# One running sum per query block in the attention, and one program for the scan and the last expert stage

## The chip, the cores and the metric

The kernel runs on one core of one Trainium2 chip. Its time is device time in microseconds (us) from launch to end. The engines are called PE (matrix products), DVE (VectorE), ACT (ScalarE), POOL (GpSimd) and SP (SyncE, which issues most transfers). Each has its own instruction stream and they meet only at semaphores.

## The reference, cut to what matters

Two layers work on an input of 4 batches of 1024 tokens of 128 values, float32:

```
h = layernorm(x) * (1 + ca) + sa
x = x + ga * attention(h)          # 16 query heads, 4 key heads, causal, 64 wide, rotary
h = layernorm(x) * (1 + cb) + sb
x = x + gb * experts0(h)           # 8 experts, best 2 per token, weighted
h = layernorm(x) * (1 + ca') + sa'
x = x + ga' * selective_scan(h)    # h_t = a_t * h_(t-1) + b_t u_t, state of 16 per channel
h = layernorm(x) * (1 + cb') + sb'
for k in 0, 1:                     # first and second choice of each token
    rows of an expert in token order, at most 512 of them (capacity)
    y_k = gelu(rows @ w1[e]) @ w2[e]; scattered back to the tokens
x = x + gb' * (y_0 * p_0 + y_1 * p_1 + bias)
```

The softmax of the attention divides each row of `probs @ v` by the row's sum of `probs`.

## The kernel before

**Stages.** The kernel runs four programs one after the other, each a `Block` in which every engine gets its stream: the attention (to about 1050 us of the trace), the first expert layer (to about 1290), the selective scan (to about 1600), and the last expert stage. At the end of a block all engines meet before the next block starts: in the trace these are the instructions of line 3087 (a drain of each engine and semaphore events).

**Attention.** It works through 16 groups (4 batches by 4 key heads), one every 59.35 us. In a group, query block `qb` (128 queries of 4 heads) meets key blocks `kb` = 0 to `qb`; each pair is a unit, 36 of them. For a unit PE makes the scores (step `s2`, L722 and L723), ACT the exponential into one of 9 `prob` tiles (L937), POOL zeroes what lies above the diagonal when `kb` = `qb` (L974), and PE adds `prob @ v` into `ps_o` (step `pv`, L739). For the row sums POOL adds the `prob` tiles of a run of units into one of two `acc` tiles (L986 for the first two, L989 for each further one), and PE then multiplies that `acc` by ones into `ps_l` (step `sum`, L751). `RUNS` says which units make a run. The units come in batches (`BATCHES`); query blocks 6 and 7 are cut into two batches each (units 0 to 3, and the rest), and in this kernel each of these parts is a run of its own, with an `acc` and a product with ones of its own, so that a group has 10 runs, 9 of more than one unit. `ps_l` gathers both products. After the last unit of an odd query block ACT takes the inverse (L941, L945) and DVE scales (L863).

The order of all steps of all engines is written by `attention_plan`, which gives each step a place in units of a group. Beside the second pass of a group it weaves in the first pass of the next one (`s1`: L708 on PE, L850 on DVE, a row maximum) and the rotation of the one after it (`rot`: L690 on PE, L824 and L825 on DVE, L958 on POOL; `join_rot` and `split` follow). `spread` places the units by weights; a group of late steps weighs 0.45 for each `pv` or `sum` in it, and 0.3. Engines run their steps in this order and wait only on semaphores.

**Scan.** Per batch 16 groups of 8 channels: DVE forms the input and scans (L2697, L2705, L2711), POOL multiplies the states by C (`hc`, L3025), PE folds the 16 states (L2676). Of the last group POOL does the first half of `hc` and DVE the other (L2831). Around that `scan_plan` weaves the routing of earlier batches to the last experts: output projection, norm (`rstd3`, `dev3`, `norm3`), router scores, `choose` (best expert, L1129 to L1154), `prob` (ACT, L2933 and L2937), `weigh` (L1160 to L1166), `count` and `place` (the slot of a token at its expert, to L1198), and `send`: for each of a batch's 8 tiles POOL issues one indirect DMA that scatters 128 rows to `slots_in[0]` (L1273). Sends of batch 0 stand in the scan of later batches; those of batches 1, 2 and 3 stand after its end, batch 2's after `prob` and `weigh` of that batch. Then DVE places the second choice (L1234 to L1268). SP loads the last experts' weights at the end of the scan: `w1` in two halves (L3083) and `w2` (L3085, into the tile `da`). ACT and DVE split `w1` in a high and a low part (`w_hi` L304, `w_lo` L313).

**Last stage.** POOL sends the second choices (32 indirect DMAs, L1273), then for each of 16 rounds (8 experts, both choices) scatters the 4 result tiles to the tokens (64 indirect DMAs, L3275). SP fetches the 512 rows of a round (`fetch`, L3285; each waits until all sends of its choice have landed, four rounds ahead), PE turns them (L3139) and multiplies (L3151 to L3153, L3165), ACT takes the gelu (L3262), DVE weighs the results (L3211). When all results of a choice have been scattered, SP reads them back (L3303), DVE adds them to `x` (L3224), and SP stores the output.

## Time and profile before

| what | value |
|---|---|
| median of 3 runs | 1750.59 us (1746.41 to 1750.97) |
| the profiled execution | 1751.08 us, of which the span from first to last instruction 1749.2 |
| mean granted PE clock | 0.924 of full |
| busy, share of the span | PE 85%, DVE 69%, POOL 67%, weight loads of PE 59%, ACT 46% |
| attention, a full group | 59.35 us, clock 1.00 |
| sends after the scan, and the meeting of the engines | 1563 to 1605.66 us |
| last stage, to the last scatter | 1605.66 to 1732.17 us |
| reading back and storing | 1732.17 to 1749.2 us |

The span is one profiled execution. A share of busy time is a mean over stages that have different limits, so the stages are read one by one below. An engine's idle time just before an instruction is given with what ended it; "issue" there means that nothing the profile shows was waited for.

### The profile page before, as it was taken

How to read it: one execution, taken by the hardware profiler on the slowest of the kernel's cores; microseconds unless marked ns; L12 is line 12 of the kernel's file. 1: busy time of each engine (PE TensorE's matmuls, PEld its weight loads, DVE VectorE, ACT ScalarE, POOL GpSimd, SP SyncE). 2: the span in 40 equal slices, each digit the busy share in tenths (PEclk: the TensorE clock that was granted, in tenths of full speed). 3: DMA queues.
4: the chain of work that ended last, by engine and by line, in shares of the span. 5: the costliest groups of instructions: out<-in, count | busy, mean ns of one | idle time of the engine just before them, and what ended most of it. 6: DMA issues, size and time to landing. Idle time of an engine off the chain costs nothing. (4 is left out here: it accounts for less than half of the span.)

```text
span 1749.2 us, 26907 instructions
## 1 busy us (share of the span) xinstructions
PE 1484.5 (85%) x8683; PEld 1027.8 (59%) x8683; DVE 1211.5 (69%) x2820; ACT 796.6 (46%) x1384; POOL 1176.0 (67%) x1037
## 2 busy tenths in 40 slices
PE   4799899999999999999999998999976646444993
PEld 3466566766666766666766657888853222223993
DVE  6976766666776576676576613666479998995774
ACT  2245445345544345444344543534466866532431
POOL 3377677577777577777577775465677675866774
PEclk7799999999999999999999999999988868675997
DMA  6253343333332212231222103024475544542335
GB/s 181 63 108 75 78 82 74 85 73 85 73 88 64 57 37 49 62 73 37 49 57 54 37 13 90 10 65 116 115 182 145 132 121 125 141 138 82 89 106 157
DMA packets 130897, 151.72 MB, mean 87 GB/s; under 512 B 15827, under 2 KB 88927, under 8 KB 130760
## 3 DMA queue, kind: packets, MB, share of 16 engines
q1 hardware_dynamic: 123592, 135.40, 32.8%
q0 software_dynamic: 7168, 14.62, 2.8%
q8 instruction: 71, 1.16, 0.3%
q14 instruction: 66, 0.54, 0.1%
HBM read 65.56 MB, written 34.21 MB: 57 GB/s over the span
## 5 line engine op out<-in xcount | busy, mean ns | idle before, releaser
L850 DVE CUSTOM_DVE_ANT_0 ring<-ring,mask 128x128 f32<-128x128 f32 (+7 forms) x512 | 384.1, 768 | 214.7 <-PE ring L708 213.7
L937 ACT ACTIVATE prob<-ring 128x512 f32<-128x512 f32 x576 | 317.3, 598 | 303.6 <-PE ring L723 300.2
L989 POOL TENSOR_TENSOR acc<-acc,prob 128x512 f32<-128x512 f32 x272 | 348.2, 1280 | 92.7 <-ACT prob L937 69.9
L708 PE MATMUL ring<-k,x 128*128 128x512 f32 (+3 forms) x768 | 246.9, 401 | 49.8 <-ACT prob L937 16.5
L739 PE MATMUL ps_o<-prob,v 128*64 128x256 f32 x2304 | 281.7, 386 | 1.1 <-issue 0.7
L722 PE MATMUL ring<-x,k 128*128 128x512 f32 x576 | 255.9, 444 | 5.9 <-ACT prob L937 5.2
L708 PEld LDWEIGHTS ring<-k,x 128*128 128x128 f32 x768 | 135.2, 195 | 157.4 <-issue 60.3
L723 PE MATMUL ring<-x,k 128*128 128x512 f32 x576 | 227.1, 394 | 0.0
L739 PEld LDWEIGHTS ps_o<-prob,v 128*64 128x64 f32 x2304 | 154.3, 137 | 102.7 <-issue 35.4
L986 POOL TENSOR_TENSOR acc<-prob 128x512 f32<-128x512 f32 x144 | 183.8, 1277 | 45.4 <-ACT prob L937 44.0
L3025 POOL TENSOR_TENSOR hc<-st,m_crep 128x1024 f32<-128x1024 f32 x64 | 149.6, 2340 | 81.0 <-DVE st L2711 70.9
L958 POOL TENSOR_TENSOR other<-other,sin 128x512 f32<-128x512 f32 x96 | 122.5, 1276 | 85.0 <-DVE ring L825 83.9
L722 PEld LDWEIGHTS ring<-x,k 128*128 128x128 f32 x576 | 108.2, 188 | 77.5 <-issue 35.0
L974 POOL TENSOR_SCALAR_AFFINE_SELECT prob<-prob 128x512 f32<-128x512 f32 x128 | 81.4, 636 | 64.6 <-ACT prob L937 64.5
L723 PEld LDWEIGHTS ring<-x,k 128*128 128x128 f32 x576 | 108.6, 189 | 20.1 <-issue 7.1
L751 PE MATMUL ps_l<-acc,v_one 128*64 128x256 f32 x576 | 87.6, 382 | 2.3 <-POOL acc L989 2.2
L2697 DVE TENSOR_TENSOR m_ps_bu<-x_rep,m_ps_b 128x512 f32<-128x512 f32 x128 | 82.5, 677 | 2.8 <-ACT m_ps_b L2981 2.7
L1273 POOL DMA_INDIRECT slots_in<-attn_t,f_slot x64 | 69.5, 1087 | 20.8 <-issue 17.5
L2711 DVE TENSOR_TENSOR_SCAN st<-da,st,m_ps_bu 128x512 f32<-128x512 f32 x64 | 81.4, 1271 | 0.1
L941 ACT ACTIVATE ps_l<-ps_l 128x512 f32<-128x512 f32 x64 | 37.2, 582 | 95.8 <-PE ps_l L751 95.8
L863 DVE TENSOR_TENSOR attn_t<-ps_o,inv_l 128x512 f32<-128x512 f32 x64 | 43.7, 683 | 49.6 <-ACT inv_l L945 49.6
L2705 DVE TENSOR_TENSOR_SCAN st<-da,m_ps_bu 128x512 f32<-128x512 f32 x64 | 76.4, 1194 | 0.1
(421 smaller groups left out, 2822.5 us busy)
## 6 DMA issues: line engine op xcount, KB each, us to landing
x<-other SPq DMA_DIRECT2D x256, 128.0 KB, 2.3
x_rep<-u_mem SPq DMA_DIRECT2D x64, 512.0 KB, 4.8
x<-rot SPq DMA_DIRECT2D x128, 128.0 KB, 2.4
sorted_in<-zeros SPq DMA_DIRECT2D x3, 1548.0 KB, 11.4
e_sorted<-sorted_in SPq DMA_DIRECT2D x18, 258.0 KB, 3.5
sorted_out<-e_hid SPq DMA_DIRECT2D x18, 256.0 KB, 2.4
slots_in<-zeros SPq DMA_DIRECT2D x2, 2192.0 KB, 15.2
c_rows<-slots_in SPq DMA_DIRECT2D x16, 274.0 KB, 3.1
```

What stands on the lines that cost most here:

```text
L708: mm = e.matmul(ps[:, c0:c1], x1[g % 2][:, h, qs], k1[g % 3][:, c0:c1], start=True, stop=True)
L722: e.matmul(banks(step, BANK), k1[g % 3][:, ks], x1[g % 2][:, :, qs], start=True, stop=False)
L723: e.matmul(banks(step, BANK), k2[g % 3][:, ks], x2[g % 2][:, :, qs], start=False, stop=True).then_inc(s2_pe.sem, 1)
L739: mm = e.matmul(ps_o[s * D:(s + 1) * D, qb % 2 * 2 * P:(qb % 2 + 1) * 2 * P], v[g % 2][:, kb, :], prob[i % NPROB][:, s * 2 * P:(s + 1) * 2 ...
L751: mm = e.matmul(ps_l[s * D:(s + 1) * D, qb % 2 * 2 * P:(qb % 2 + 1) * 2 * P], v_one[:, :], of[:, s * 2 * P:(s + 1) * 2 * P], start=run[0][ ...
L850: e.tensor_tensor_reduce(ps, ps, mask_1[:, SEQ - n:SEQ], 1.0, -3.0 * NEG, ALU.add, ALU.min, neg_m[g % 2][:, c, h, qb % QPC:qb % QPC + 1]). ...
L937: e.activation(prob[i % NPROB][:, :], banks(("s2",) + key, BANK), ACT.Exp, scale=-1.0).then_inc(s2_exp.sem, 1)
L958: e.tensor_tensor(other[i][:, :], other[i][:, :], sin[:, cc], ALU.mult).then_inc(rotated.sem, 1)
L986: e.tensor_tensor(total[:, :], first[:, :], tile[:, :], ALU.add).then_inc(summed.sem, 1)
L989: e.tensor_tensor(total[:, :], total[:, :], tile[:, :], ALU.add).then_inc(summed.sem, 1)
L2697: e.tensor_tensor(ps_bu[:, cc], x_rep[n % NX][:, cc], ps_b[:, cc], ALU.mult).then_inc(bu_dve.sem, 1)
L3025: e.tensor_tensor(hc[(b * NG + g) % NHC][:, over], st[r][:, over], crep[b % 2][:, over], ALU.mult).then_inc(hc_pool.sem, 1)
```

## The change

Attention: `runs` now makes one run for each query block, so that query blocks 6 and 7 are added up in one `acc` over both of their batches; the `sum` step is planned once, with the batch that holds the run's last unit. A group has 8 runs, 7 of more than one unit. `spread` sees two late steps fewer, so places shift slightly: among others `rot` steps 0, 2 and 3 come one unit's exponential earlier in the order, and some `s1` steps change places with `s2` steps.

Scan: of batch 1's sends, five are planned in the scan of batch 3, after groups 11 to 15; three stay behind it. `prob` of batch 2 moves ahead to the end of the scan, `weigh` of batch 2 directly behind its `place`.

Scan and last stage: the two functions return their engine streams instead of running them, and one block runs each engine's scan stream and then its last-stage stream. SP waits for the second choice's slots before its first fetch. The load of `w2` moves from the scan's end to behind the second fetch. Both weights lie in the input in the order in which the tiles hold them, so each partition reads one contiguous run (8 KB for a half of `w1`, 16 KB for `w2`) where it read runs of 2 KB and 512 B.

```diff
 def runs():
     out = []
-    for batch in BATCHES:
-        for qb in dict.fromkeys(qb for qb, _ in batch):
-            out.append([unit for unit in batch if unit[0] == qb])
+    for qb in range(NQB):
+        out.append([unit for batch in BATCHES for unit in batch if unit[0] == qb])
     return out
...
-            late += [("pv", g) + unit for unit in batch] + [("sum", g, n) for n in dict.fromkeys(RUN_OF[unit] for unit in batch)]
+            late += [("pv", g) + unit for unit in batch] + [("sum", g, RUN_OF[unit]) for unit in batch if unit == RUNS[RUN_OF[unit]][-1]]
...
+    plan.append(("prob", late))
     while pend:
         summed()
-    plan += [("send", late - 1, i) for i in range(TPB)]
-    plan += [("out", last, 0), ("out", last, 1), ("stats", last, 0), ("count", late), ("place", late), ("stats", last, 1), ("w_hi",), ("rstd3", last)]
-    plan += [("dev3", last), ("prob", late), ("weigh", late)]
+    plan += [("send", late - 1, i) for i in range(NG - 11, TPB)]
+    plan += [("out", last, 0), ("out", last, 1), ("stats", last, 0), ("count", late), ("place", late), ("weigh", late), ("stats", last, 1), ("w_hi",), ("rstd3", last)]
+    plan += [("dev3", last)]
     plan += [("send", late, i) for i in range(TPB)]
...
+    elif b == BATCH - 3:
+        for i in range(NG - 11):
+            steps.setdefault(27 + i, []).append(("send", b, i))
...
-                e.dma_start(to, a["w1_1"][half * E1 // 2:(half + 1) * E1 // 2, :, :].rearrange("e h f -> h e f")).then_inc(taken, 16)
-            e.wait_ge(scan_dve.sem, scan_dve.at[last])
-            e.dma_start(w2[:, :, :, :], a["w2_1"].rearrange("e (c f) n -> f e c n", f=P)).then_inc(w2_in, 16)
-
-        with nc.Block() as block:
...
+                e.dma_start(to, a["w1_1"][:, half * E1 // 2:(half + 1) * E1 // 2, :]).then_inc(taken, 16)
+
+        return vector, tensor, scalar, gpsimd, sync
...
+            e.wait_ge(second.slotted, 1)
             for n in range(NBUF - 1):
                 fetch(n)
+                if n == 1:
+                    e.dma_start(w2[:, :, :, :], a["w2_1"]).then_inc(consts_in[0], 16)
...
-        with nc.Block() as block:
...
+        return vector, tensor, scalar, gpsimd, sync
...
+        def gpsimd(e):
+            scan[3](e)
+            last[3](e)
...
+        with nc.Block() as block:
+            block.vector(vector)
+            block.tensor(tensor)
+            block.scalar(scalar)
+            block.gpsimd(gpsimd)
+            block.sync(sync)
```

## Rows read from the trace of the kernel before

**Rows 1.** Busy time by engine in two windows; columns PE, PEld, DVE, ACT, POOL, clock, DMA.
```profile
521.85:581.20 59.35, 57.91 (x336) 37.19 (x335) 41.60 (x98) 28.06 (x54) 45.48 (x41) 1.00 0.24 54
1605.66:1732.17 126.51, 111.91 (x768) 102.41 (x768) 88.35 (x193) 43.85 (x49) 97.56 (x96) 0.93 0.35 102
```

**Rows 2.** Timeline of PE in a group's end: start, us, instruction, idle before it.
```profile
570.66 1.95 PE L739 MATMUL ps_o<-prob,v 128*64 128x256 f32 x16
572.43 0.60 PE L751 MATMUL ps_l<-acc,v_one 128*64 128x256 f32 x4
572.97 0.74 PE L708 MATMUL ring<-k,x 128*128 128x512 f32 x2
577.25 0.60 PE L751 MATMUL ps_l<-acc,v_one 128*64 128x256 f32 x4
```

**Rows 3.** Groups of PE instructions by line, attention: busy, mean ns, idle, releaser.
```profile
L751 PE MATMUL ps_l<-acc,v_one 128*64 128x256 f32 x574 | 87.4, 382 | 2.3 <-POOL acc L989 2.2
```

**Rows 4.** Groups of POOL instructions by line, attention.
```profile
L989 POOL TENSOR_TENSOR acc<-acc,prob 128x512 f32<-128x512 f32 x272 | 348.2, 1280 | 92.7 <-ACT prob L937 69.9 <-POOL acc L986 0.9
```

**Rows 5.** Timeline of POOL at the end of the same group.
```profile
564.55 1.28 POOL L986 TENSOR_TENSOR acc<-prob 128x512 f32<-128x512 f32 x1 [1.86 <-ACT prob L937]
...
568.34 1.29 POOL L989 TENSOR_TENSOR acc<-acc,prob 128x512 f32<-128x512 f32 x1 [1.10 <-ACT prob L937]
...
574.87 0.64 POOL L974 TENSOR_SCALAR_AFFINE_SELECT prob<-prob 128x512 f32<-128x512 f32 x1 [1.34 <-ACT prob L937]
575.59 1.29 POOL L989 TENSOR_TENSOR acc<-acc,prob 128x512 f32<-128x512 f32 x1
```

**Rows 6.** Timeline of POOL from the scan of batch 3 to the end.
```profile
1501.03 1.01 POOL L1273 DMA_INDIRECT slots_in<-attn_t,f_slot  x1 [0.17 <-issue]
...
1555.86 2.35 POOL L3025 TENSOR_TENSOR hc<-st,m_crep 128x1024 f32<-128x1024 f32 x1 [1.12 <-DVE st L2711]
1559.34 3.57 POOL L3025 TENSOR_TENSOR hc<-st,m_crep 128x1024 f32<-128x1024 f32 x2 [1.13 <-DVE st L2711]
...
1575.63 5.82 POOL L1273 DMA_INDIRECT slots_in<-attn_t,f_slot  x1 [2.39 <-DVE attn_t L1166]
...
1599.65 0.97 POOL L1273 DMA_INDIRECT slots_in<-attn_t,f_slot  x1 [0.30 <-issue]
1604.85 0.17 POOL L3266 MEMSET c_limits<- 128x4 f32 x3 [4.23 <-POOLq L3087]
1605.66 0.97 POOL L1273 DMA_INDIRECT slots_in<-attn_t,f_slot  x1 [0.64 <-issue]
...
1731.20 0.97 POOL L3275 DMA_INDIRECT by_token<-c_res,c_goal  x1 [0.30 <-issue]
```

**Rows 7.** Timeline of DVE after the scan and at the last result.
```profile
1570.00 0.17 DVE L1198 TENSOR_TENSOR f_slot<-f_late,f_base 128x8 int32<-128x8 f32 x1
...
1575.71 4.89 DVE L313 TENSOR_TENSOR w_1lo<-x_rep,w_1hi 128x512 fp32r<-128x512 f32 x8
...
1586.13 0.17 DVE L1198 TENSOR_TENSOR f_slot<-f_late,f_base 128x8 int32<-128x8 f32 x1
...
1594.09 0.19 DVE L1268 TENSOR_TENSOR f_slot<-second 128x32 int32<-128x32 f32 x1
...
1721.41 0.61 DVE L3211 SCALAR_TENSOR_TENSOR c_res<-c_dn,c_rows,c_slot_gate 128x128 f32<-128x128 f32 x2 [1.11 <-PE c_dn L3165]
```

**Rows 8.** Timeline of PE at the third round's rows.
```profile
1616.09 0.60 PE L3139 MATMUL c_tr<-ident,c_rows 128*128 128x128 f32 x4
```

**Rows 9.** DMA issues by line: KB each, median us to landing.
```profile
da<-in_w SPq DMA_DIRECT2D x1, 0.5 KB, 15.2
c_rows<-slots_in SPq DMA_DIRECT2D x16, 274.0 KB, 3.1
slots_in<-attn_t,f_slot POOLq DMA_INDIRECT x64, 2.5
```

**Rows 10.** Groups of POOL instructions by line, 1605.6 to 1732.2 us.
```profile
L3275 POOL DMA_INDIRECT by_token<-c_res,c_goal x32 | 32.2, 1008 | 9.7 <-issue 8.5 <-DVE c_res L3211 0.9 <-DVE wo L3211 0.3
```

More of the change, by code:

```diff
@@ L2437, in selective_scan @@
 def selective_scan(nc, sems, a, u_mem, w_tap, w_in, x, h_t, h, row, tokens, bias, spare, wo, marks, weights, loaded, mod_t, gate_bc, ident, eps,
-                   stats, mv, first, slots_in, sent, sorted_out, sorted_slot, back, begun_scan, rooms, second, w_split, w_from, w2, w2_in):
+                   stats, mv, first, slots_in, sent, sorted_out, sorted_slot, back, begun_scan, rooms, second, w_split, w_from):
     plan = scan_plan()
@@ L3082, in sync, with capacity_experts @@
             for half, (to, taken) in enumerate(w_from):
-                e.dma_start(to, a["w1_1"][half * E1 // 2:(half + 1) * E1 // 2, :, :].rearrange("e h f -> h e f")).then_inc(taken, 16)
-            e.wait_ge(scan_dve.sem, scan_dve.at[last])
-            e.dma_start(w2[:, :, :, :], a["w2_1"].rearrange("e (c f) n -> f e c n", f=P)).then_inc(w2_in, 16)
-        with nc.Block() as block:
-            block.vector(vector)
-            block.tensor(tensor)
-            block.scalar(scalar)
-            block.gpsimd(gpsimd)
-            block.sync(sync)
-def capacity_experts(nc, sems, w_split, first, second, consts_in, past, x, row, room, old_gates, w2, back, bias, gate_bc, ident, sent,
+                e.dma_start(to, a["w1_1"][:, half * E1 // 2:(half + 1) * E1 // 2, :]).then_inc(taken, 16)
+        return vector, tensor, scalar, gpsimd, sync
+def capacity_experts(nc, sems, a, w_split, first, second, consts_in, past, x, row, room, old_gates, w2, back, bias, gate_bc, ident, sent,
                      slots_in, by_token, out):
@@ L3308, in sync @@
             e.wait_ge(stored.sem, stored.n + TILES // 4 * 16)
-        with nc.Block() as block:
-            block.tensor(tensor)
-            block.vector(vector)
-            block.scalar(scalar)
-            block.gpsimd(gpsimd)
-            block.sync(sync)
+        return vector, tensor, scalar, gpsimd, sync
 def program(nc, a, out):
@@ L3383, in program, with vector, tensor, scalar @@
         second = SecondChoice(nc, sems, first, second_room)
-        selective_scan(nc, sems, a, u_mem, w_tap, w_in, x, h_t, h, row, tokens, bias, spare, wo, marks, scan_tiles, scan_in, mod_t[1], gates[1][0], ident, eps,
-                       stats, mv, first, slots_in, sent, sorted_out, sorted_slot, back, begun_scan, rooms, second, w_split, w_from, w2, w2_in)
+        scan = selective_scan(nc, sems, a, u_mem, w_tap, w_in, x, h_t, h, row, tokens, bias, spare, wo, marks, scan_tiles, scan_in, mod_t[1], gates[1][0], ident, eps,
+                       stats, mv, first, slots_in, sent, sorted_out, sorted_slot, back, begun_scan, rooms, second, w_split, w_from)
         returned = [t[:, 0:table].rearrange("p (t n) -> p t n", n=HID) for t in (rooms[0], second_back)]
-        capacity_experts(nc, sems, w_split, first, second, (w2_in, 16), past, x, row, wo[:, :, :, :].rearrange("p k j n -> p (k j n)"),
+        last = capacity_experts(nc, sems, a, w_split, first, second, (w2_in, 16), past, x, row, wo[:, :, :, :].rearrange("p k j n -> p (k j n)"),
                          gates[0], w2, returned, bias, gates[1][1], ident, sent, slots_in, by_token, out)
+        def vector(e):
+            scan[0](e)
+            last[0](e)
+        def tensor(e):
+            scan[1](e)
+            last[1](e)
+        def scalar(e):
+            scan[2](e)
+            last[2](e)
+        def gpsimd(e):
+            scan[3](e)
+            last[3](e)
+        def sync(e):
+            scan[4](e)
+            last[4](e)
+        with nc.Block() as block:
[4 more added lines that the diff above has]
+            block.sync(sync)
 def constants():
@@ L3436 @@
         "d_param": arr["L1_attn_D_param"].reshape(HID, 1), "w_out": arr["L1_attn_W_out"],
-        "router_w": arr["L1_ffn_router_w"], "w1_1": arr["L1_ffn_w1"], "w2_1": arr["L1_ffn_w2"],
+        "router_w": arr["L1_ffn_router_w"], "w1_1": arr["L1_ffn_w1"].transpose(1, 0, 2), "w2_1": arr["L1_ffn_w2"].reshape(E1, F1 // P, P, HID).transpose(2, 0, 1, 3),
         "bias": arr["L1_ffn_bias"].reshape(1, 1, HID),
```

## The prediction, made before the changed kernel was run

> **What bounds the kernel now.** I read first the busy time by engine in windows, then the timelines of the engines that looked full, and last the chain of waits, because the chain is misleading here. Two stretches matter.
>
> In the attention a full group takes 59.35 us, of which PE is busy 57.91 and POOL 45.48 [rows 1]. PE is the bound: the products with ones waited only 2.3 us for POOL's sums in the whole attention [rows 3]. POOL is second, and its idle time lies in gaps that wait for ACT's exponentials [rows 5].
>
> From the scan's end to the last scatter the bound is POOL, though the chain of waits names PE for most of it. POOL issues indirect DMAs back to back: the idle time before them is "issue", 0.30 us each [rows 6, 10], and the 96 of the last stage run from 1605.66 to 1732.17 (1731.20 and 0.97) [rows 6], while PE is busy 111.91 of these 126.51 us [rows 1]. The decisive row is at the end: DVE has the last result at 1722.02 (1721.41 and 0.61) [rows 7], but the last four scatters, which carry it, begin only at 1731.20 - 3 x 1.27 = 1727.4. POOL is 5.4 us behind. So whatever lets POOL begin its second choices earlier shortens the kernel, and PE may be late by some us for nothing.
>
> **Part 1: the product with ones.** A batch's 16 records of `pv` start at 570.66, the product with ones at 572.43 and the next step at 572.97 [rows 2]. So 16 records take 1.77 us, 0.11 each; the four of a product occupy 0.54, of which some 0.10 is the change to a step of another shape, which stays. The price is 4 x 0.11 = 0.44. Two products go from each of 16 groups: 0.88 us a group, 14.1 in all. Below this lies zero (if PE then waits), above it 2 x 0.54 x 16 = 17.3.
>
> POOL pays: the first unit of each part began its run without an addition of its own, so each joined run costs one addition more, 1.28 us [rows 4], or 2.56 us a group and 41 us in all. The mean leaves room (45.48 + 2.56 of 58.5), but what counts is the last stretch of a group, where query block 7 ends in the sum that PE waits for. POOL's gaps there are 1.86, 1.10 and 1.34 us, 4.30 in all [rows 5]. Into them go one addition for block 6 and one for block 7, 2.56, and perhaps 0.13 each for waiting on the sum before (two additions in a row stand 0.1 to 0.15 further apart than their 1.28, read off the same timeline as an estimate); and PE, being 0.44 earlier at block 7's first unit and 0.88 at its last, shortens the gaps by up to 0.88. 2.56 + 0.26 + 0.88 = 3.70 against 4.30: it fits, but with little to spare. At the end POOL's sum is ready at 576.88 and PE takes it at 577.25 [rows 2, 5], a slack of 0.37. By units: block 7's fourth unit starts near 567.9, five operations of 1.28 follow (three additions, a rotation, another addition), the mask and its addition end near 576.4, and PE now wants it at 577.25 - 0.88 = 576.37. I take a loss of 0.23 a group, so 0.65 gained, 16 x 0.65 = 10.4 us. The shifted order of rotations, `s1` and `s2` changes when score banks come free; the trace can't show that, and I bound it by 0.3 a group either way, 5 us. The two `acc` tiles are no new limit: the tile of block 7 was block 5's, whose product stands a batch earlier in the order.
>
> **Part 2: batch 1's sends in the scan.** A send beside `hc` costs 1.01 + 0.17 = 1.18 [rows 6]; POOL's gap there is 1.12 to 1.13 [rows 6], so four sends make POOL late by 0.06 each. The fourth is different: the last two `hc` (3.57 us from 1559.34, without a gap between them) now have a send between them, and the last half `hc` ends at 1562.91 + 1.2 + 0.2 = 1564.3. Behind it stand PE's last fold and DVE's product, but DVE was then busy with `choose` and the other half of `hc`, so I charge 0.4 of the 1.4 to what follows (bounds 0 and 1.4). The queue after the scan has 3 + 8 + 8 sends in place of 24.
>
> **Part 3: POOL from there.** Five, six, seven and the one after group 15: 4 x 1.27, until 1569.4. Batch 2's sends waited for `weigh` until 1575.63 [rows 6]; its `place` was ready at 1570.17 [rows 7], and with `weigh` right behind it (three DVE instructions, some 0.7) and the 0.4 they start at 1571.3. Eight take 10.2; one of them falls into the split of `w1`, as before: that send took 5.82 in place of 0.97 beside DVE's 4.89 us at L313 [rows 6, 7]. Entering the split some 0.7 late it loses 4.2. So batch 2 is sent by 1585.7, and POOL then waits for `place` of batch 3, 1586.30 + 0.4 = 1586.7 [rows 7]: this, not POOL, now sets the start. Eight more end at 1586.7 + 7 x 1.27 + 0.97 = 1596.6, in place of 1600.62 [rows 6]: 4.0 gained, where five sends alone are 6.4.
>
> Then POOL sat 4.23 us in the meeting of the engines, and its next send began 0.81 after that, 5.04 after the last [rows 6]. In one program the 0.81 stays and the 4.23 goes; the second choice's slots, ready at 1594.28 [rows 7] and then 0.4 later, are in time. The second sends start at 1597.4: 8.2 us earlier. If only the meeting's time were saved it would be 4.2; if all five sends counted, 6.4 + 4.2 = 10.6.
>
> **Part 4: what is late next.** SP may fetch when the last send has landed, 2.5 after its issue [rows 9]: 1595.6 + 2.5 + 0.5 = 1598.6, and it was 1604.85, so PE starts 6.2 earlier and has the last result near 1715.8, while POOL reaches its last four scatters at 1727.4 - 8.2 = 1719.2. POOL stays the bound by 3.4 us. The load of `w2` is hidden as long as PE loses less than that. Its old landing took 15.2 us beside both halves of `w1` [rows 9]; alone and in long runs I take half. Then the third round's rows, now behind it on SP, land some 10 us after the first fetch and PE wants them 11.2 after it (1616.09 against 1604.85) [rows 6, 8]. At the full 15.2 they are 5.5 us late, 2.1 more than POOL's lead, so `w2` can cost 0 to 2.1; I take 0. The faster `w1` changes nothing, because its split stands behind DVE's norm in the order.
>
> On the transfers behind `w2` the Trainium skill speaks against this change: "DMA: Bandwidth & Descriptors", section "Two DMAs through the same engine are not ordered", says that within one queue of one engine descriptors start in order, so a fetch put behind 2 MB can't overtake it. No row of before shows a fetch behind a large load; by that rule with the old landing the total would be 2.1 more, which is the rival D below.
>
> **Sum.** 10.4 + 8.2 = 18.6 off the profiled execution's 1751.08 (the span of 1749.2 and 1.9 around it) gives 1732.5. The median of the runs is 0.5 lower, within their spread, so I say 1732.5.
>
> **The rivals.** A: PE gains nothing in the attention, because the exponentials and POOL's sums pace the end of a group; the 0.37 us of slack speaks for it, the 2.3 us of waiting in all against it. Only 8.2 remains: 1742.9. B, the other side: POOL becomes the bound of each group. Its place is the run of additions for block 7. If the rotation that now stands ahead of block 6's last two additions makes POOL wait for DVE, the 1.86 gap is used up by the wait. Then 3.70 meets 4.30 - 1.86 = 2.44 and PE is held 1.26 - 0.37 = 0.89, plus a like wait of about 1.6 at the next two rotations, 2.5 against the 0.88 saved: 1.6 x 16 = 26 longer, less 8.2, so 1769. It decides against the change from 1.4 us of waiting a group (0.88 + 8.2 / 16); POOL's 13.9 idle us in a group speak against it. C: both parts work fully, nothing of the 0.88 is lost and the five sends count whole: 14.1 + 10.6, 1726.4; but batch 3's `place` speaks against it. D: `w2` holds PE beyond POOL's lead: 1734.6, inside the forecast's range.
>
> **Chances.** Forecast (with D) 0.66, from 1725 to 1741; A 0.20; C 0.05 counted at the lower end; B 0.09. The range 1725 to 1745 takes in A and leaves out B and a little at either end. A measurement here tells about 0.3%, 5.3 us, from no change. Faster: nearly all of the forecast, of C and most of A, 0.86; the same 0.06, from A with a loss beside it; slower 0.08, from B.
>
> **What would show it.** Right: 28 records of products of ones with an `acc` a group in place of 36, 448 in all; a full group near 58.7 us; wait of L751 for POOL at most some us more; the second sends near 8 us earlier behind the scan's last `hc`, with no gap of 4 us; the third round's rows of PE without a wait; the last scatter begun 18 us earlier. Wrong: groups of 59.3 us or more with PE waiting at L751 or for `prob`, batch 3's `place` later than 24 us after the last half `hc`, or a gap in POOL's scatters that ends with DVE's result, which would mean that PE bounds the last stage.

## The result: slower, and the profile after

The changed kernel takes **1774.58 us** (median of 4 runs, 1773.61 to 1776.3), the kernel before 1749.55 in the runs beside it: a ratio of 1.0143, 95% interval 1.0125 to 1.0161. The forecast was 1732.5, within 1725 to 1745. The profiled execution has a span of 1774.6 us.

Where did 25 us go? The two timelines are laid side by side at four places: the first `memset` behind the meeting of the engines at the attention's end, a half `hc` near the scan's end (the fifth from the last), the first second send, and the last scatter.

| place | before | after | later by |
|---|---|---|---|
| attention's end (first `e_comb_t`) | 1067.84 | 1100.77 | 32.9 |
| the half `hc` | 1548.91 | 1581.96 | 33.05 |
| first second send | 1605.66 | 1631.50 | 25.84 |
| last scatter | 1731.20 | 1756.56 | 25.36 |

So the tail won 7.7 us (8.2 were forecast), and the attention, where 10.4 were to be won, lost 32.9. In its groups it is TensorE that waits. First the view of PE's waits from 100 us to the end of the attention, before and then after; columns: waiting line, releaser, us in total, times, longest.

```profile
PE ring L708 <- ACT prob L937: 16.2, 36, 1.4
PE ring L722 <- ACT prob L937: 4.4, 15, 0.6
PE ring L708 <- DVE neg_m L850: 4.0, 3, 2.0
PE ps_l L751 <- POOL acc L989: 2.2, 4, 0.7
```

```profile
PE ring L707 <- DVE neg_m L849: 36.3, 30, 1.8
PE ring L707 <- ACT prob L936: 17.2, 35, 1.6
PE ring L721 <- ACT prob L936: 9.1, 28, 0.4
```

`neg_m` is VectorE's row maximum of a score step `s1`. TensorE's wait for it at L707, the next `s1`, grew from 4.0 to 36.3 us; its waits for exponentials at L707 and L721 grew by 1.0 and 4.7. It isn't a wait for data: the next `s1` needs nothing of that maximum but the score bank in which it is taken. A group's end in PE's timeline, before:

```profile
500.01 0.99 PE L708 MATMUL ring<-k,x 128*128 128x512 f32 x4
500.94 1.95 PE L739 MATMUL ps_o<-prob,v 128*64 128x256 f32 x16
...
504.74 1.03 PE L708 MATMUL ring<-k,x 128*128 128x512 f32 x4
505.70 1.52 PE L739 MATMUL ps_o<-prob,v 128*64 128x256 f32 x12
```

and the same steps after, with VectorE's rows beside them:

```profile
509.54 0.51 PE L707 MATMUL ring<-k,x 128*128 128x512 f32 x2
511.59 0.68 PE L707 MATMUL ring<-k,x 128*128 128x512 f32 x2 [1.54 <-DVE neg_m L849]
...
515.57 0.62 PE L707 MATMUL ring<-k,x 128*128 128x512 f32 x2
518.00 0.53 PE L707 MATMUL ring<-k,x 128*128 128x512 f32 x2 [1.81 <-DVE neg_m L849]
518.46 2.63 PE L738 MATMUL ps_o<-prob,v 128*64 128x256 f32 x12
520.87 1.07 PE L750 MATMUL ps_l<-acc,v_one 128*64 128x256 f32 x4
```

```profile
510.53 0.95 DVE L849 CUSTOM_DVE_ANT_0 ring<-ring,mask 128x768 f32<-128x768 f32 x1
511.40 0.14 DVE L849 DVE_READ_ACCUMULATOR2_ANT neg_m<- 128x1 f32 x1
...
516.57 1.22 DVE L849 CUSTOM_DVE_ANT_0 ring<-ring,mask 128x1024 f32<-128x1024 f32 x1
517.71 0.14 DVE L849 DVE_READ_ACCUMULATOR2_ANT neg_m<- 128x1 f32 x1
```

Before, two score steps stood back to back (four records in one row, no bracket): they had different banks. After, the second has to wait until VectorE is through with the first: it starts 0.05 us after 511.54 and 0.15 after 517.85, the ends of the two reads. The last two PE rows show a second, smaller price, which only some of these waits bring: 12 records of `pv` take 2.63 us where they took 1.52, under a lower granted clock. Columns of the windows as in [rows 1], of after:

```profile
488.90:551.20 62.30, 56.75 (x318) 35.81 (x317) 40.96 (x97) 25.86 (x50) 47.40 (x42) 0.97 0.34 85
517.00:522.00 5.00, 4.00 (x19) 2.09 (x19) 1.74 (x4) 0.00 (x0) 2.08 (x2) 0.67 0.71 159
```

It is 0.67 over 517 to 522, a mixture of the two levels (2.4 and 1.2 GHz), right behind two waits of 1.54 and 1.81 us. Between the two waits, over 512 to 517, it is 1.00. The same two waits come in three groups: behind the pair that ends at 784.13 the 12 records take 2.54 us, behind the one that ends at 253.17 they take 1.52 at a clock of 1.00. So most of the loss is the waits themselves. The first line answers to the first of [rows 1]: 62.3 us hold 56.75 of PE, where 59.35 held 57.91. GpSimd, on which the prediction had its eye, is not what TensorE waits for: the groups that answer to [rows 3] and [rows 4] (columns as there, 100 to 1100 us) are

```profile
L750 PE MATMUL ps_l<-acc,v_one 128*64 128x256 f32 x436 | 67.8, 388 | 3.9 <-POOL acc L988 3.0
L988 POOL TENSOR_TENSOR acc<-acc,prob 128x512 f32<-128x512 f32 x332 | 424.9, 1280 | 118.4 <-ACT prob L936 89.2 <-POOL acc L985 0.4
```

The products with ones wait 3.9 us, and GpSimd is idle *longer* ahead of its additions (118.4 against 92.7 us), though it has more of them.

Why should taking out two products move the banks? The places of the steps come from `spread`, which shares out a group by weight: a late batch weighs 0.45 a step. Two sums fewer are two weights fewer in the total by which a group is shared out, so the `s2`, `pv` and sums behind its start get other places. The banks are then dealt in that order, each step taking what is due to come free first. Counted in the plan, one step before and 15 after get a bank straight from the bank step ahead of them; the 15 are all score steps behind score steps, one in each of 12 groups and a second one in three of them. The group shown is one of the three. These 15 waits, of 1.54 us in the 12 groups and 1.81 in the three, make 23.9 of the 36.3 us; most of the rest are waits of 0.76 to 1.05 us of a score step that has one rotation between itself and the score step whose banks it takes (501.98 in this group).

The tail went nearly as it was worked out. GpSimd's timeline after, answering to [rows 6] (all 33.05 later in itself):

```profile
1595.15 1.00 POOL L1272 DMA_INDIRECT slots_in<-attn_t,f_slot  x1 [0.16 <-issue]
1596.17 1.28 POOL L3028 TENSOR_TENSOR hc<-st,m_crep 128x512 f32<-128x512 f32 x1
...
1605.42 0.97 POOL L1272 DMA_INDIRECT slots_in<-attn_t,f_slot  x1 [2.97 <-DVE attn_t L1165]
...
1609.25 5.63 POOL L1272 DMA_INDIRECT slots_in<-attn_t,f_slot  x1 [0.30 <-issue]
...
1621.16 0.97 POOL L1272 DMA_INDIRECT slots_in<-attn_t,f_slot  x1 [1.18 <-DVE f_slot L1197]
...
1630.18 0.97 POOL L1272 DMA_INDIRECT slots_in<-attn_t,f_slot  x1 [0.30 <-issue]
1631.14 0.20 POOL L3262 MEMSET c_limits<- 128x4 f32 x3
1631.50 0.97 POOL L1272 DMA_INDIRECT slots_in<-attn_t,f_slot  x1 [0.16 <-issue]
...
1756.56 0.97 POOL L3271 DMA_INDIRECT by_token<-c_res,c_goal  x1 [0.30 <-issue]
```

The idle 4.23 us ahead of the `memset` are gone. DVE has its last result at 1751.18, which answers to the last of [rows 7]:

```profile
1750.57 0.61 DVE L3207 SCALAR_TENSOR_TENSOR c_res<-c_dn,c_rows,c_slot_gate 128x128 f32<-128x128 f32 x2 [1.11 <-PE c_dn L3161]
```

### The profile page after: what moved, and what is told of

The parts are those of the page before. It is cut to its first block and busy times, and to the rows that moved or that the text cites. A ratio compares the mean times of both kernels' runs of the same rounds, so it can differ in the third digit from the quotient of the medians.

```text
span 1774.6 us, 26688 instructions
## 1 busy us (share of the span) xinstructions
PE 1479.3 (83%) x8555; PEld 1022.3 (58%) x8555; DVE 1216.3 (69%) x2820; ACT 797.1 (45%) x1384; POOL 1216.8 (69%) x1069
## 3 DMA queue, kind: packets, MB, share of 16 engines
q1 hardware_dynamic: 121928, 135.40, 32.2%
## 5 line engine op out<-in xcount | busy, mean ns | idle before, releaser
L988 POOL TENSOR_TENSOR acc<-acc,prob 128x512 f32<-128x512 f32 x336 | 430.0, 1280 | 118.8 <-ACT prob L936 89.2
L707 PE MATMUL ring<-k,x 128*128 128x512 f32 (+3 forms) x768 | 237.1, 381 | 76.8 <-DVE neg_m L849 45.3
L721 PE MATMUL ring<-x,k 128*128 128x512 f32 x576 | 267.9, 465 | 10.8 <-ACT prob L936 10.0
L707 PEld LDWEIGHTS ring<-k,x 128*128 128x128 f32 x768 | 138.1, 194 | 168.7 <-issue 57.0
L722 PE MATMUL ring<-x,k 128*128 128x512 f32 x576 | 227.1, 394 | 0.0
L985 POOL TENSOR_TENSOR acc<-prob 128x512 f32<-128x512 f32 x112 | 142.9, 1277 | 32.5 <-ACT prob L936 31.2
L721 PEld LDWEIGHTS ring<-x,k 128*128 128x128 f32 x576 | 108.2, 188 | 92.8 <-issue 46.8
L722 PEld LDWEIGHTS ring<-x,k 128*128 128x128 f32 x576 | 108.8, 189 | 23.9 <-issue 12.9
L828 DVE TENSOR_TENSOR ring<-ring,other 128x512 f32<-128x512 f32 x96 | 69.2, 721 | 10.4 <-POOL other L957 10.4
```

What stands on the lines that cost most here:

```text
L707: mm = e.matmul(ps[:, c0:c1], x1[g % 2][:, h, qs], k1[g % 3][:, c0:c1], start=True, stop=True)
L721: e.matmul(banks(step, BANK), k1[g % 3][:, ks], x1[g % 2][:, :, qs], start=True, stop=False)
L722: e.matmul(banks(step, BANK), k2[g % 3][:, ks], x2[g % 2][:, :, qs], start=False, stop=True).then_inc(s2_pe.sem, 1)
L985: e.tensor_tensor(total[:, :], first[:, :], tile[:, :], ALU.add).then_inc(summed.sem, 1)
L988: e.tensor_tensor(total[:, :], total[:, :], tile[:, :], ALU.add).then_inc(summed.sem, 1)
```

## The experiments

One theory and its rivals. **Theory 1**: the new places and, through them, the banks cost the 33 us. **Theory 2**: the work does, GpSimd's two additions more in each group and the accumulator held over both parts. Sixteen kernels ran, in four lots of four, each lot on one chip beside the kernel before. In this table, "end" is the first `memset` behind the attention, and "waits" the sum of the lines of PE's waits at `ring` (the score banks) from 100 us to that end; both are read from one profiled execution, whose time lies within 6 us of the kernel's median.

| kernel | median us | ratio, 95% | end | waits |
|---|---|---|---|---|
| before | 1749 | 1 | 1067.84 | 31.8 |
| after | 1774.6 | 1.0143 (1.0125 to 1.0161) | 1100.77 | 68.6 |
| keep_places | 1749.5 | 1.0003 (0.9989 to 1.0016) | 1073.52 | 40.9 |
| replan_only | 1790.8 | 1.0242 (1.0220 to 1.0265) | 1107.07 | 68.6 |
| tail_only | 1743.0 | 0.9971 (0.9957 to 0.9986) | 1068.12 | 32.0 |
| merge_only | 1742.5 | 0.9961 (0.9950 to 0.9972) | 1067.59 | 32.7 |
| old_banks | 1782.3 | 1.0195 (1.0167 to 1.0224) | 1108.57 | 72.9 |
| new_banks | 1817.2 | 1.0387 (1.0366 to 1.0409) | 1138.08 | 91.8 |
| fewer_products | 1738.8 | 0.9944 (0.9926 to 0.9962) | 1058.02 | 32.1 |
| more_additions | 1754.6 | 1.0028 (1.0015 to 1.0042) | 1071.25 | 32.2 |
| apart_after | 1752.7 | 1.0019 (1.0009 to 1.0029) | 1077.20 | 48.2 |
| holds_after | 1771.5 | 1.0135 (1.0108 to 1.0162) | 1096.02 | 64.4 |
| holds_keep | 1788.2 | 1.0210 (1.0179 to 1.0240) | 1112.01 | 67.5 |
| holds_tail | 1777.5 | 1.0170 (1.0146 to 1.0194) | 1103.51 | 61.3 |
| split_last | 1744.9 | 0.9976 (0.9961 to 0.9990) | 1067.27 | 40.7 |
| split_four | 1741.6 | 0.9954 (0.9938 to 0.9970) | 1065.14 | 36.7 |
| apart_tail | 1754.9 | 1.0032 (1.0018 to 1.0046) | 1083.72 | 39.4 |
| apart_split | 1754.3 | 1.0032 (1.0017 to 1.0046) | 1079.23 | 43.4 |

**Places against work: keep_places and replan_only.** The first is the changed kernel with the old weights; the second the kernel before with the new ones.

```diff
--- after
+++ keep_places
-                    second.append((0.45 * len(late) + 0.3, *late))
+                    second.append((0.45 * (len(late) + (j in (6, 8))) + 0.3, *late))
--- before
+++ replan_only
-                    second.append((0.45 * len(late) + 0.3, *late))
+                    second.append((0.45 * (len(late) - (j in (6, 8))) + 0.3, *late))
```

> The changed kernel, but the planner's weight for each batch of late steps counts the missing sum as if it were still there, so every step of the attention stage has the place and the score banks that it had before the change; only the two sums of the first parts (16 products for the 8 groups of a batch, 32 in all) are gone and the four additions of a part have become one chain. Theory 1, the planner (two late steps fewer move all the others, a score step of block 6 then gets the banks of the score step just before it, and TensorE waits for VectorE's row maximum): the meeting of the engines at the end of attention comes back from 1100.6 us to 1057 to 1068 us, the waits of about 1.5 and 1.8 us for neg_m ahead of the score steps are gone, and the time is 1731 to 1742 us, which is the kernel before less the tail's 7.7 us and less 0 to 10 us for the products. Theory 2, the work (two additions more for each group on GpSimd, and an accumulator that is held from the first part to the second): nothing of the 33 us comes back, 1760 to 1776 us.

> The kernel before, but the planner's weight for the late steps of blocks 6 and 7 counts one less, so that the steps have the places of the changed kernel while all sums, additions and products are those of before; the tail is the tail of before. Theory 1 (the planner): attention ends 33 to 43 us later, the waits for neg_m ahead of the score steps appear, and the time is 1780 to 1795 us. Theory 2 (the work): 1745 to 1755 us, as before.

replan_only computes and adds exactly what the kernel before does, and is 42 us slower: 1790.8. Its waits for banks sum to 68.6 us, as in the changed kernel, and the longest line is the same:

```profile
PE ring L708 <- DVE neg_m L850: 36.1, 30, 1.8
```

So the places alone do it, and Theory 2 falls as the cause of the loss. But keep_places missed its forecast too: at 1749.5 it gets back what the places cost and not the 10 us of the products. Set against tail_only, the merge costs 6.5 us there. That is taken up below.

**The tail: tail_only and merge_only.** The first is the changed kernel with the attention of before, the second has in addition the sends and the routing steps back in their old order.

```diff
--- after
+++ tail_only
-    for qb in range(NQB):
-        out.append([unit for batch in BATCHES for unit in batch if unit[0] == qb])
+    for batch in BATCHES:
+        for qb in dict.fromkeys(qb for qb, _ in batch):
+            out.append([unit for unit in batch if unit[0] == qb])
...
--- tail_only
+++ merge_only
-    plan += [("send", late - 1, i) for i in range(NG - 11, TPB)]
+    plan += [("send", late - 1, i) for i in range(TPB)]
...
-    elif b == BATCH - 3:
-        for i in range(NG - 11):
-            steps.setdefault(27 + i, []).append(("send", b, i))
```

> The changed kernel with the runs and the sums of before, so the attention stage is that of before and everything behind it (the sends beside the scan, the moved steps, the one block, the later load of w2) is that of the change. Both theories: the 7.7 us by which the tail is shorter in the changed kernel's trace stay, 1739 to 1744 us. If the tail gained only because attention ended late, it is 1747 to 1752 us.

> The kernel before with the scan and the last stage in one block and the later load of w2 in its new layout alone; the sends of batch 1 stay behind the scan, and the routing steps keep their order. The forecast put 4.2 us on the end of the meeting. Theory 1: 1743 to 1746 us, so most of the 6.0 us that the tail alone gave is the meeting. Theory 2 (the gain came from the sends that went into the scan): 1747 to 1750 us.

The tail is worth 6.0 us by the medians (interval 2.4 to 7.5), 8.1 in the trace: from the half `hc` at 1549.02 to the last scatter at 1723.21 it takes 174.19 us, before 182.29. merge_only is as fast, 1742.5, and its trace takes 176.22 for the same stretch. So one program for both stages (with the later load of `w2` and the new layouts, which no run takes apart) is most of the gain, 6.1 of 8.1 us; what the five moved sends and the routing steps add is 2.0 us in the traces and nothing that the medians can tell.

**Order against banks: old_banks and new_banks.** The planner runs twice; `taken` holds the banks that the other plan deals.

```diff
--- after
+++ old_banks
+        for at, step in attention_plan(1):
+            if step[0] in HOLD:
...
+                low = taken[step] = min(range(NBANK - n + 1), key=lambda i: max(held[i:i + n]))
...
-                low = min(range(NBANK - n + 1), key=lambda i: max(held[i:i + n]))
+                low = taken[step]
```

Here `attention_plan(1)` is the plan with the old weights; new_banks has the two plans the other way round.

> The changed kernel with its own order of steps, but each score step takes the banks that the plan of before gave it. Theory 1a (what costs is the banks: a score step in the banks of the one just before it waits for the row maximum): most of the 33 us comes back, 1735 to 1750 us, and few waits for neg_m are left. Theory 1b (what costs is the order of the steps): 1765 to 1780 us. Theory 2 (the additions): 1765 to 1776 us, with no change in GpSimd's waits.

> The changed kernel with the places (and so the order) that the steps had before, but the banks of the score ring that the changed plan gives each step: the counterpart of the kernel with the new order and the old banks (1782.3 us). Theory 1a (the choice of banks alone costs): 1770 us or more. Theory 1b (the order of the steps costs, whatever the banks): 1745 to 1756 us, near the 1749.5 us of the kernel with old places and old banks. Theory 1c (order and banks fit one another, and any pair that was not chosen together pays): 1760 us or more, with waits of TensorE for VectorE's row maximum or for ScalarE's exponential that neither old plan had.

Both are slower than the changed kernel. In new_banks the order of before stands, and nothing but the banks is different: 67.7 us over keep_places. In old_banks the waits for the maximum are gone, and others stand in their place, a score step behind a score of the second kind whose exponential isn't read out yet:

```profile
PE ring L714 <- ACT prob L943: 58.3, 108, 1.6
```

So the banks suffice to lose 68 us, but the old banks don't mend the new order: each order came out faster with the banks dealt for it than with the other's (1c).

**Another dealing for the new order: apart_after and holds_after.** Both keep the order of the changed kernel.

```diff
--- after
+++ apart_after
+                turning = [i for i in range(NBANK) if held[i] > at and had[i] and had[i][0] not in ("s1", "s2")]
-                low = min(range(NBANK - n + 1), key=lambda i: max(held[i:i + n]))
+                low = min(range(NBANK - n + 1), key=lambda i: (any(j in turning for j in range(i, i + n)), any(j in latest for j in range(i, i + n)), max(held[i:i + n])))
...
+                latest = range(low, low + n)
--- after
+++ holds_after
-HOLD = dict(turn=0.06, rot=0.15, v=0.06, rows=0.04, out=0.04, s1=0.05, s2=0.04)
+HOLD = dict(turn=0.06, rot=0.13, v=0.06, rows=0.04, out=0.04, s1=0.05, s2=0.05)
```

> The changed kernel with its own order and its own estimates, but a step takes the bank of the bank step just before it only where nothing else is left, and no bank in which a rotation still works: 3 steps for 15 take a bank from the step just before them, but 57 for 34 from the one two before, and 234 for 145 from the third. Theory 1 (the step just before is what counts): 1740 to 1760 us. Theory 1c (the second and third before count as well, since a row maximum takes VectorE 0.8 to 1.2 us and a bank step of TensorE 0.4 to 0.9 us): nothing is won, 1770 to 1790 us. Theory 1b (the order): 1765 us or more.

> The changed kernel with its own order of steps, in which only the planner's estimates of how long a step holds its bank are others (a score of the second kind 0.05 for 0.04 of a group, a rotation 0.13 for 0.15). Counted in the plan, one step takes a bank straight from the bank step just before it (15 in the changed kernel, 1 in the one before, 27 with the new order and the old banks, 15 in the old order with the new banks) and 31 from the one two before (34, 47, 55, 58). Theory 1 (what costs is a bank taken straight from the step just before, which makes TensorE wait for another engine to read it out): most of the 33 us comes back, 1738 to 1756 us. Theory 1b (the new order itself costs): 1765 us or more. Under both GpSimd's additions stay as in the changed kernel.

apart_after comes to 1752.7: with order, sums and additions of the changed kernel, 22 of its 25 us are gone by the choice of banks alone. The waits for exponentials at that line grow from 17.2 to 25.1, and the wait for the maximum falls from 36.3 to

```profile
PE ring L709 <- DVE neg_m L851: 16.3, 21, 1.6
```

That settles the main cause: not the order in itself, and not the merge. It doesn't mend everything: the attention still ends 9.4 us later than before. holds_after missed by its own reason: its number is that of 1b, but not by the order. It has as few steps straight behind one another as the kernel before, and is hardly better than the changed one; the shorter estimate hands out a rotation's bank before VectorE has split it, a wait that no other kernel above has:

```profile
PE ring L707 <- DVE rot L841: 32.6, 28, 2.5
```

**The same estimates in the old order: holds_keep and holds_tail.** The edit is that of `HOLD` (rotation 0.13, second scores 0.045), on keep_places and on tail_only.

> The kernel with merged sums in the old places (1749.5 us), with the estimates 0.045 for a score of the second kind and 0.13 for a rotation, so that 1 and 10 steps for 1 and 47 take a bank from the step just before and from the one two before. It asks what the merge gives once TensorE doesn't wait for banks. Theory 1: the waits for the row maximum that the merge brought (6.0 us) and some of those for the exponential (16.7 and 5.0 us) go, 1730 to 1742 us. Theory 2 (the merge costs by GpSimd's additions, which come ahead of the rotations): 1745 to 1752 us.

> The kernel with the tail of the change and the attention stage of before (1743.0 us), with the same two estimates as the kernel with merged sums in the old places, so the order of steps is that one's too, and the banks are the same. The difference of the two is the merge alone with fewer waits for banks. Theory 1: this one 1733 to 1743 us, and the merge 3 to 8 us faster than it. Theory 2: the merge 3 to 8 us slower than it, as with the old estimates.

Both theories missed for both kernels, which are 38.7 and 34.5 us slower than the kernels from which they were made, with 42.3 and 40.5 us of that same new wait; the merge costs 10.7 us between them, more than the 3 to 8 of Theory 2. The count of how many steps lie between two uses of a bank, from which I chose these estimates, is no measure by itself: here the longest waits are for VectorE's work on a rotation, not for a neighbouring score step. What they do show is the size of the lever: some 35 us for 0.02 in one estimate and 0.005 in another.

**The parts of the merge by themselves: fewer_products and more_additions.**

```diff
--- before
+++ fewer_products
+                    if run[-1][1] < qb:
+                        mm = e.matmul(ps_l[0:D, qb % 2 * 2 * P:qb % 2 * 2 * P + 2], v_one[:, :], of[:, 0:2], start=True, stop=True)
+                    else:
...
--- before
+++ more_additions
+                        if run[0][1]:
+                            e.tensor_tensor(total[:, :], first[:, :], tile[:, :], ALU.add).then_inc(consts, 1)
...
                         e.tensor_tensor(total[:, :], first[:, :], tile[:, :], ALU.add).then_inc(summed.sem, 1)
```

> The kernel before, in which the products with ones of the first parts of blocks 6 and 7 are cut to one product of 2 columns each, so the row sums of these first parts are left out; places, banks, additions and tail are those of before. It prices the products alone. Theory P (TensorE sets the pace of a group, as the forecast had it): 32 products of 0.44 us less, 1735 to 1741 us, attention 8 to 14 us shorter. Theory Q (TensorE waits that time elsewhere, for a score bank): 1745 to 1750 us.

> The kernel before with one addition of GpSimd more for block 6 and one for block 7 in each group (the first addition of each second part is made twice), 1.28 us each, 32 in all; products, places and tail are those of before. It prices the additions alone. The kernel with old places and merged sums took 6.5 us more than the one with the tail alone (1749.5 against 1743.0 us), so if the products gave 8 to 14 us, the additions cost 15 to 20 us. Theory P (that is where it went: GpSimd's rotations come later behind the additions and VectorE waits for them): 1760 to 1770 us, and VectorE's wait for the rotation product grows from 4.3 us to over 15 us. Theory Q (the products gave nothing, and the additions cost little): 1750 to 1757 us. If GpSimd bounded each group, it were 41 us, 1790 us.

The products give 9.8 us, in the attention (1058.02 against 1067.84): Theory P of that pair, and 0.8 of the 0.88 us that [rows 2] promise a group (39.1 us between a full group's two `rows` steps in place of 39.9). The additions cost less than I thought, 4.9 us by the interval 2.6 to 7.4 and 3.4 in the trace, and nothing at all in a full group: 39.9 as before. The rotation's product does come later, but nobody is held by it:

```profile
DVE ring L829 <- POOL other L958: 14.3, 27, 0.8
```

(4.3, 13, 0.3 in the kernel before.) So apart the two are worth −9.8 + 3.4 = −6.4 us of attention. In the new places that is just what the merge gives: 1100.77 against replan_only's 1107.07, 6.3 us. In the old places it costs 5.7.

**Where the merge loses it in the old places: split_last and split_four.** `run_of(g, unit)` gives the old two runs to the groups in `APART`, on top of keep_places.

```diff
--- keep_places
+++ split_last
-RUNS = runs()
-RUN_OF = {unit: n for n, run in enumerate(RUNS) for unit in run}
+RUNS = runs() + [[(qb, kb) for kb in part] for qb, parts in ((6, (range(4), range(4, 7))), (7, (range(4), range(4, 8)))) for part in parts]
+APART = (GROUPS - 1,)
...
--- split_last
+++ split_four
-APART = (GROUPS - 1,)
+APART = range(HKV - 1, GROUPS, HKV)
```

> The kernel with merged sums in the old places (1749.5 us), with the two sums of each block back in the last group of the attention stage alone. In the profiles, what lies behind the last transposed row maxima of the last group until the meeting of the engines takes 44.0 us in the kernel before, 43.7 us with fewer products, and 46.1 to 47.0 us where GpSimd makes more additions: there the chain of additions stands on the path. Theory 1: these 2 to 3 us come back, 1746 to 1748 us, and the stretch is 44 us. Theory 2 (the 3 us are elsewhere): 1749 to 1750 us.

> The kernel with merged sums in the old places, with the two sums back in the last group of each of the four batches (4 groups of 16). Behind three of these lies the output projection of a batch, where the merged kernel's stretches took 109.5 us against 105.3 us before. Theory 1 (GpSimd's later additions push the work at the boundary, TensorE waits there for VectorE's scaled rows and runs on at half clock): the 4 us and the 3 us of the last group come back, 1741 to 1745 us. Theory 2 (the boundary differs by chance from one execution to the next): 1746 to 1748 us, as with the last group alone.

split_last comes to 1744.9, just below Theory 1's 1746 to 1748, with the stretch of 44 us that it forecast; split_four, at 1741.6, is within Theory 1's range. GpSimd's last group in keep_places, and then in split_last:

```profile
1061.20 6.95 POOL L988 TENSOR_TENSOR acc<-acc,prob 128x512 f32<-128x512 f32 x5
1068.10 0.63 POOL L973 TENSOR_SCALAR_AFFINE_SELECT prob<-prob 128x512 f32<-128x512 f32 x1
1068.82 1.26 POOL L988 TENSOR_TENSOR acc<-acc,prob 128x512 f32<-128x512 f32 x1
1073.52 0.99 POOL L2160 MEMSET e_comb_t<- 128x512 f32 x2 [3.44 <-POOLq L1054]
```

```profile
1060.67 1.28 POOL L993 TENSOR_TENSOR acc<-acc,prob 128x512 f32<-128x512 f32 x1
...
1063.04 1.26 POOL L993 TENSOR_TENSOR acc<-acc,prob 128x512 f32<-128x512 f32 x1
1067.27 1.00 POOL L2165 MEMSET e_comb_t<- 128x512 f32 x2 [2.98 <-POOLq L1059]
```

In the last group no projections of a next group fill TensorE any more, and GpSimd makes five additions without a gap, where in a full group [rows 5] it waits for exponentials. So here its additions set the pace, and two more of them are on the path. From the last `shift` to the end it is 43.8 us in split_last and 47.0 in keep_places. With the other three groups at a batch's end split as well, the stretches with the output projections come back from 109.5 to 103.7 us; the one at 336 us had looked like this in keep_places:

```profile
337.87 0.44 PE L707 MATMUL ring<-k,x 128*128 128x384 f32 x1 [2.03 <-DVE scaled L869]
338.25 2.83 PE L738 MATMUL ps_o<-prob,v 128*64 128x256 f32 x12
```

```profile
336.00:342.00 6.00, 4.13 (x21) 2.25 (x21) 4.08 (x16) 0.60 (x1) 2.97 (x5) 0.72 0.40 88
```

Again a wait of some 2 us, then slower records, 12 in 2.83 us, under a granted clock of 0.72. A single one of these stretches varies by 2 us among the kernels with the old sums (34.2 to 36.6), so their 4 to 6 us are less sure than the 3 of the last group. The other twelve groups keep the merge, and a full one takes 39.6 to 39.7 us: 0.2 to 0.3 won, not 0.8. The likely reason, which no run takes apart, is that TensorE now comes early enough to meet VectorE's maximum, and that GpSimd's later rotations delay this maximum: in keep_places

```profile
PE ring L721 <- DVE neg_m L849: 6.0, 13, 0.7
DVE ring L828 <- POOL other L957: 18.6, 28, 1.3
```

**The rule of apart_after in the old order: apart_tail and apart_split**, the same edit of `low` on tail_only and on split_four.

> The kernel with the tail of the change and the attention stage of before (1743.0 us), with the banks chosen by the rule that gave the changed kernel 22 us back: none in which a rotation works, and the one of the bank step just before only where nothing else is left. Theory 1 (that rule is better in any order): under 1743 us, 1730 to 1740 us. Theory 1c (the banks of before already fit the order of before, any other choice makes waits): 1743 to 1765 us.

> The kernel with the two sums back in the last group of each batch and merged in the other 12, old places, with the banks by the same rule as the tail's kernel beside it. Theory 1: 2 to 6 us faster than that one, since the twelve merged groups save TensorE 0.3 to 0.8 us each. Theory 2 (merging costs as soon as GpSimd's additions push the rotations): 2 to 6 us slower than that one.

The rule that saved 22 us there costs 12 here. It is no better rule in general, and Theory 1c holds here. Between the two kernels both theories missed: the merge in twelve groups makes no difference that can be told (1754.3 and 1754.9).

fewer_products leaves out the row sums of the first parts, so its 1738.8 is only a price. Of the others the fastest are split_four, 0.9954 of before (0.9938 to 0.9970), and merge_only, 0.9961; both beat both kernels, and their intervals overlap.

## Why the prediction was wrong

**The step that failed** is one sentence of Part 1: "The shifted order of rotations, `s1` and `s2` changes when score banks come free; the trace can't show that, and I bound it by 0.3 a group either way, 5 us." The mechanism was named and its size was not worked out. It is 39.2 us (replan_only's attention), 2.5 a group, eight times the bound. 0.3 came from no row. And the trace could show it: the one step that the plan of before puts straight behind the user of its banks, in the third group, has the wait,

```profile
186.56 0.68 PE L708 MATMUL ring<-k,x 128*128 128x512 f32 x2 [2.00 <-DVE neg_m L850]
```

so one such step in each of 16 groups is 32 us by that row, where 30 waits of 36.3 us came. The plan is arithmetic in the kernel's own text; dealing out the banks in both orders shows the one pair before and the 15 after. This would have put "slower" among the likely outcomes; the prediction gave it 0.08, and for another reason.

**The products** (0.88 a group at most): 0.8 in a full group and 9.8 in all by themselves, where the sum had 14.1 for them alone and 10.4 after GpSimd's share was taken off. The price in a full group held; that all 16 groups give it isn't shown. **The additions**: GpSimd's three gaps do take them in a full group, as worked out (39.9 us with and without); the cost, 3.4 in the trace against the 3.7 (0.23 a group) charged, falls elsewhere, so that its size is near is luck: it is 2.0 in the last group, where there are no gaps (46.07 us from its last `shift` to the end in more_additions, 44.05 before), and 1.4 ahead of it, as much as the start of the attention varies by from kernel to kernel (first `shift` at 45.3 to 46.7). The last group was not looked at. **Their sum** doesn't stand in the old places, for the reason that split_last and split_four show.

**Rival B** had the right sign and, at 1769, the nearest time, by a wrong road: GpSimd was to be the bound, and it waits more than before, so that number is luck. Its one piece that the traces bear out is small: VectorE waits longer for rotations (4.3 to 18.6 us in keep_places), beside waits of TensorE for the maximum of 0.46 us on average, 13 in all. Rival A's 1742.9 is nearly what tail_only measured, whose attention is the old one.

**Parts 2 and 3**, put into the time of before by 33.05: batch 2's sends start at 1572.4 (forecast 1571.3), batch 3's at 1588.1 (1586.7), the second ones at 1598.45 (1597.4). All are 1.1 to 1.4 late, for two reasons. Of the 1.5 us by which the last half `hc` ends later than before, 0.4 were charged to what follows; the last step of `place` starts 0.7 later for batch 2 (1603.77) and 1.0 later for batch 3 (1620.21). And the sum put nothing between DVE's result and the send that waits for it, which is 0.87 us for batch 2 (1604.55 to 1605.42) and 0.78 for batch 3 (1620.38 to 1621.16). So the sends give 2.6 us (tail_only's last first send ends 2.56 earlier, measured from the half `hc`), not 4.0. The meeting gives more than its 4.23: the gap between sends goes from 5.04 to 0.35, and the last stage's sends and scatters take 0.5 us less. 8.2 forecast, 7.7 found: that the sum is so near is in part luck, as the sends were forecast too high and the meeting too low.

**Part 4**: GpSimd stays the bound of the last stage, but narrowly. Its fourth scatter from the end begins at 1751.67, 0.5 us behind DVE's last result; 3.4 were forecast. PE's end came 3.9 us earlier, not 6.2. `w2` lands in 10.0 us (half of 15.2 was taken), the rows of the rounds in 3.4 where it was 3.1:

```profile
c_rows<-slots_in SPq DMA_DIRECT2D x16, 274.0 KB, 3.4
...
da<-in_w SPq DMA_DIRECT2D x1, 2048.0 KB, 10.0
```

The third round's `c_tr` has no wait (1645.24, no bracket), so Rival D did not come about; no run here shows by itself whether a fetch is held by a load ahead of it.

**Open** is which steps of the new order make the 16.3 us of waits that apart_after still has, how much of the boundary stretches is chance, and why the granted clock falls behind some of the longer waits and not behind others.

A rule of the Trainium skill fits what the runs showed ("Perfetto Trace Analysis", section "Optimizing Tensor Performance"): independent groups of matmuls should rotate through different PSUM banks, so that another engine's reading out overlaps the next group. This trace agrees: 23.9 us of waits lie between the two steps of the 15 pairs that don't rotate.

## What to carry to other kernels

Where a planner deals out places and buffers by weights, taking a step out is an edit to every step behind it: work out the new order and who inherits whose buffer before pricing the step, or keep the old weights and see the step's own price. A buffer taken over from the step just ahead costs the time of that step's reader, each time round (1.54 us here for a read that ends 1.01 us after it starts). And an engine with slack in the steady state has none in the last round, when the work that made its gaps has run out: price that round by itself.

## What the runs showed that I had not expected

- A wait of some 2 us can cost TensorE more than itself, and need not: behind those at 518.00 (after) and 337.87 (keep_places) the granted clock is 0.67 and 0.72, and twelve `pv` records take 2.63 and 2.83 us in place of 1.52; behind the one at 253.17 (after), with the same waits ahead of it, the clock is 1.00 and they take 1.52.
- The two estimates of holds_tail, moved by 0.02 and 0.005 of a group, change the time by 34.5 us; the whole change, with its gains and losses, moved it by 25.
- The indirect send beside the split of `w1` stalls as before, 5.63 us in place of 0.97, with VectorE's eight subtractions taking 4.90: the stalled one is now the fourth send of batch 2 and no more the first, and it costs the same.
